# Heads' outputs transposed by the tensor engine instead of by DMA, and thirteen x tiles loaded ahead of the wait for the scatters

## What was changed

The DMA transposes are gone. TensorE transposes O[w] in four blocks, three windows later, in the first step of a window, after the weighted sum; ScalarE copies the 512 columns out in the next step, ahead of its exponential. The last window's turn comes in the expert stage, at chunk 1. The register load for the first expert's number moves ahead of the second chunk's transposes. The buffers of x and g tiles of the last stage change places, so that thirteen x tiles instead of ten are asked for before the wait for the scatters; the other three go between the loads of g.

```diff
-        x_t = [W[:, (t + 4) % 16 * 2048:((t + 4) % 16 + 1) * 2048].bitcast(F32) for t in range(NT)]
-        g_t = [W[:, 32768 + t * 1024:32768 + (t + 1) * 1024] for t in range(NT)]
+        x_t = [W[:, 8192 + t * 2048:8192 + (t + 1) * 2048].bitcast(F32) for t in range(NT)]
+        g_t = [W[:, (t + 40) % 48 * 1024:((t + 40) % 48 + 1) * 1024] for t in range(NT)]
...
+            if i == 0 and 0 <= u - 3 < NW:
+                piece["o", u - 3] = len(piece)
...
-                for w in (2 * T - 2, 2 * T - 1):
-                    if 0 <= w < NW:
-                        transpose_heads(w)
...
-            for t in range(10):
+            for t in range(13):
                 if t % 4 == 0:
                     E.wait_ge(s_z, 17 + t // 4)
                 load_xt(t)
...
             for t in range(NT):
                 load_gt(t)
-                if 4 <= t < 10:
-                    load_xt(t + 6)
+                if 3 <= t < 6:
+                    load_xt(t + 10)
...
+            def heads_transposes(w):
+                n = piece["o", w]
+                E.wait_ge(s_oev, 2 * w + 2)
+                E.wait_ge(*copied(n - 2))
+                for c in range(4):
+                    ins = E.transpose(psT[:, bank(n) + c * 128:bank(n) + (c + 1) * 128], O[w][:, c * 128:(c + 1) * 128], id_bf)
+                ins.then_inc(s_tr, 1)
...
                 if i % 2 == 0 and 0 <= u - 2 < NW:
                     weighted(u - 2, i // 2)
+                if i == 0 and 0 <= u - 3 < NW:
+                    heads_transposes(u - 3)
...
+                if T == 16 and s == 5:
+                    E.wait_ge(s_gidx, 1)
+                    chosen = load_choice(0)
                 if T == 16 and s in (3, 5):
                     ffn_transposes((s - 3) // 2)
 
-            E.wait_ge(s_gidx, 1)
-            chosen = load_choice(0)
...
+            def heads_copy(w):
+                n = piece["o", w]
+                E.wait_ge(s_tr, n + 1)
+                E.copy(out=OT[:, w * 512:(w + 1) * 512], in_=psT[:, bank(n):bank(n) + 512]).then_inc(s_tb[n % 2], 1)
...
+                if i == 1 and 0 <= u - 3 < NW:
+                    heads_copy(u - 3)
```

More of the change, by code:

```diff
@@ L181, in build_program @@
         s_oev = sem("s_oev")
-        s_ot = [sem("s_ot0"), sem("s_ot1")]
         s_oh = sem("s_oh")
@@ L217, in build_program @@
                 piece["x", T + 3] = len(piece)
+            if i == 0 and 0 <= u - 3 < NW:
+                piece["o", u - 3] = len(piece)
             if i >= 1 and 0 <= u - 1 < NW:
                 piece["p", u - 1, i - 1] = len(piece)
-        for c in range(NS):
+            if T == 16 and s in (3, 5):
+                piece["f", (s - 3) // 2] = len(piece)
+        piece["o", NW - 1] = len(piece)
+        for c in range(2, NS):
             piece["f", c] = len(piece)
@@ L265, in store_xn @@
                 E.dma_start(out=xn_d[(ch - 1) * 128:ch * 128, :], in_=xnbf[ch % 2]).then_inc(s_xw[ch % 2], 16)
[L267 to L272, removed]
             for ch in range(3):
@@ L560, in o_proj @@
                     E.wait_ge(s_wo_in, 16 * HB)
-                    E.wait_ge(s_ot[0], 16 * NT)
-                    E.wait_ge(s_ot[1], 16 * NT)
+                    E.wait_ge(*copied(piece["o", NW - 2]))
+                    E.wait_ge(*copied(piece["o", NW - 1]))
                 if t == 1:
@@ L619, in tensor_program @@
                     chosen = load_choice(c + 1)
+                if c == 1:
+                    heads_transposes(NW - 1)
                 if 1 <= c < NS - 1:
@@ L1026, in scalar_program @@
             for c in range(NS):
+                if c == 1:
+                    heads_copy(NW - 1)
                 ffn_silu(c)
```

## The computation

```
xn = layernorm(x)
q, k, v = xn @ Wq + bq, xn @ Wk + bk, xn @ Wv + bv
probs = softmax(q . k over the 256 keys around the token)
s = (probs . v, heads joined) @ Wo + bo
chosen = argmax(xn @ gate_w.T)
g = silu(xn + xn @ expert_w[chosen].T)
y = x + s * g
```

## Where the time went without the edit

| quantity | value |
|---|---|
| time, median of 3 runs | 432.07 us (430.55 to 433.55) |
| profiled execution | 432.99 us, span of the slowest core 431.4 us |
| spans of cores 0 to 7 | 420.3, 430.4, 419.0, 427.7, 431.0, 421.7, 431.4, 430.2 us |
| busy in the span: PE, DVE, ACT, POOL | 81%, 68%, 48%, 41% |
| DMA packets | 43,721, of which 19,985 under 512 B |
| chain that ended last | PE 49%, DMA 13%, DVE 12%, issue 10%, ACT 9% |

### One profiled run, no edit

How to read it: one execution, slowest core, us unless ns; L and a number is a source line. 1 busy time by engine, 2 the same in 40 slices (tenths; PEclk the granted TensorE clock), 3 DMA queues, 4 the chain that set the end, 5 groups by cost and what they waited for, 6 DMA issues and landing times.

```text
span 431.4 us, 11695 instructions; the slowest of 8 cores (419.0 to 431.4 us)
## 1 busy us (share of the span) xinstructions
PE 350.0 (81%) x3978; PEld 242.3 (56%) x3994; DVE 292.9 (68%) x521; ACT 205.5 (48%) x438; POOL 176.4 (41%) x128
## 2 busy tenths in 40 slices
PE   0547898788888788889887755899999999999990
PEld 0536676667776666667765534555555554445440
DVE  2546888788889588888898983444455353376386
ACT  1544777777787487777876554132222222000000
POOL 0024445315443353154432213056664622096384
PEclk9979999999999899999999985899999999999996
DMA  7980695994988949949798289348994579899974
GB/s 203 331 316 26 113 161 125 162 205 90 166 142 157 208 55 177 192 112 167 131 146 113 27 137 186 95 130 170 197 231 147 87 166 318 290 296 314 317 291 195
DMA packets 43721, 76.48 MB, mean 177 GB/s; under 512 B 19985, under 2 KB 20114, under 8 KB 43026
## 3 DMA queue, kind: packets, MB, share of 16 engines
q0 software_dynamic: 13152, 30.94, 39.4%
q1 hardware_dynamic: 27776, 36.22, 33.6%
q10 hardware_dynamic: 2738, 8.59, 5.7%
HBM read 71.80 MB, written 18.61 MB: 210 GB/s over the span
## 4 chain that ended last, share of the span: by engine, by line
PE 49%; DMA 13%; DVE 12%; issue 10%; ACT 9%; SPq 3%; DVEq 2%; another core or an unknown queue 1%; ACTq 0%; POOLq 0%
PE psA L551 18%; PE psB L441 10%; ACT PP L979 8%; PE psP L472 7%; DMA W<-g_d 6%; DVE nmx L672 6%; DMA W<-wq 5%; PE psA L455 4%; PE psP L526 3%; DMA g_d<-VO,QX 2%; PE psB L494 2%; PE psB L489 1%; PE psB L424 1%; PE psB L419 1%; SPq L296 1%
## 5 line engine op out<-in xcount | busy, mean ns | idle before, releaser
L979 ACT ACTIVATE PP<-psA,nmx 128x288 bf16<-128x288 f32 x256 | 112.9, 502 | 49.6 <-DVE nmx L672 48.6
L672 DVE TENSOR_REDUCE nmx<-psA 128x2 f32<-128x576 f32 x128 | 94.6, 749 | 12.7 <-PE psA L460 12.3
L321 POOL TENSOR_SCALAR QX<-X,stats,rstd 128x1024 bf16<-128x1024 f32 x14 | 52.9, 3781 | 111.1 <-ACT rstd L956 111.1
L551 PE MATMUL psA<-W,QX 128*128 x357 | 82.1, 379 | 1.7 <-issue 1.1
L441 PE MATMUL psB<-QX,W 128*128 128x128 bf16 x1024 | 69.5, 223 | 8.8 <-DVE W L652 4.8
L441 PEld LDWEIGHTS psB<-QX,W 128*128 128x128 bf16 x1024 | 61.0, 100 | 10.7 <-issue 10.6
L989 ACT COPY PP<-psP 128x768 bf16<-128x768 bf16 x64 | 52.0, 812 | 23.5 <-PE psP L472 19.8
L455 PE MATMUL psA<-KV,QX 64*128 64x288 bf16 x256 | 38.7, 294 | 25.2 <-ACT PP L979 22.8
L551 PEld LDWEIGHTS psA<-W,QX 128*128 128x128 bf16 x368 | 35.2, 98 | 39.1 <-issue 1.0
L472 PE MATMUL psP<-c_bf,PP 128*128 128x128 bf16 x576 | 51.0, 227 | 5.0 <-ACT PP L979 4.1
L393 POOL TENSOR_TENSOR W<-W 128x1024 f32<-128x1024 f32 x15 | 35.2, 2357 | 23.6 <-DVE W L837 23.5
(11 more groups left out here) (127 smaller groups left out, 481.1 us busy)
## 6 DMA issues: line engine op xcount, KB each, us to landing
W<-expert_t POOLq DMA_DIRECT2D x8, 2048.0 KB
W<-x_halo SPq DMA_DIRECT2D x20, 512.0 KB, 14.6
y<-W ACTq DMA_DIRECT2D x15, 512.0 KB, 9.2
X<-x_halo SPq DMA_DIRECT2D x14, 512.0 KB, 8.5
W<-wq SPq DMA_DIRECT2D x4, 1024.0 KB, 17.6
xn_d<-QX SPq DMA_DIRECT2D x16, 256.0 KB, 4.9
W<-g_d SPq DMA_DIRECT2D x16, 256.0 KB, 18.5
PP<-wo POOLq DMA_DIRECT2D x8, 256.0 KB
```

Of the source, the lines that this page charges most:

```text
L321: E.tensor_scalar(out=xnbf[ch % 2], in0=x_ch[ch], scalar1=stats2[:, (ch % 2) * 2:(ch % 2) * 2 + 1], scalar2=rstd[:, ch % 2:ch % 2 + 1], op ...
L551: ins = E.matmul(z[:, half * 512:half * 512 + 512], xT[c % 2][:, hb * 128:(hb + 1) * 128], w, start=(hb == 0), stop=(hb == HB - 1))
L672: E.reduce_max(nmx[:, (k % 4) * 2:(k % 4) * 2 + 2], psA[:, at:at + 1024].rearrange("p (a b) -> p a b", a=2)[:, :, 0:288], axis=AX, negate= ...
L979: ins = E.activation(out=P[w % 2][:, g * 1152 + i * 288:g * 1152 + (i + 1) * 288], in_=psA[:, at + g * 512:at + g * 512 + 288], func=AF.Ex ...
```

## Timing with the edit

Run time went up by 1.6%.

The change made the kernel slower: 440.23 us against 432.56 us (medians), a ratio of 1.0155, 95% interval 1.0078 to 1.0232. Repeated on another occasion beside the experiments, it was 1.0192 (1.0139 to 1.0246).

What follows compares the result with a forecast made beforehand. The prediction took attention to be bound by a loop of TensorE, VectorE and ScalarE, none always busy. Its terms summed as 432 + 6 (attention) - 6 (change of stage) - 1 (register load) - 4 (last stage) = 427 us, range 417 to 436.

Steps and rivals of the forecast that it cites:

- three x tiles moved ahead of the scatters' wait take 1.5 MB out of the stretch in which g lands: Last stage: moving these loads earlier relieves VectorE's waits for g; gain bounded by TensorE's own work, -4 us.
- The forecast of a better end: Last stage: VectorE's waits for g (3.99 us, then 0.80 us) and its late last tiles would improve, within -4 us.
- +6 us: Attention: two thirds of the added 9 us of TensorE charged; most of ScalarE's 17 us of copies vanish in idle time.
- the wait for the maximum: Attention: ScalarE idles 48.6 us before its exponentials; most of the added copy time was expected to vanish there.
- the slow cores win 6 us: Change of stage: without the 32 DMA transposes' traffic, waits for first gather and unknown queue shrink, -6 us.
- the 20.14 us that the prediction gave for the last four transposes: Change of stage: the last four DMA transposes were said to last 20.14 us on SyncE while slow cores wait.
- 1 us more off: Change of stage: the earlier register load takes perhaps 1 us off.
- The other side: Attention: copy delays each window's exponential, 0.5 us a window (16 us); the rest gives back 11; 437 us; slower: chance 0.18.

## Afterwards

### Why the prediction was wrong

The prediction said 427 us, 5 less than before; the kernel takes 440, some 8 more. **The main cause is the three x tiles that the change puts ahead of the loads of g, the experts' outputs that the last stage multiplies by.** With them, the first tile of g is multiplied 7.0 us after its load is issued instead of 3.4 (means of the cores), and TensorE, which needs the first tile's PSUM for the fifth, stands there for 5.7 us instead of 1.1. With ten tiles ahead again and all else as changed, the ratio to the kernel before fell from 1.0192 to 1.0050 (1.0006 to 1.0093). The thirteen tiles alone, with DMA transposes as before, took 438.8 and 442.6 us. Sixteen made that delay 12.0 us.

*The step that failed most: "three x tiles moved ahead of the scatters' wait take 1.5 MB out of the stretch in which g lands", for 4 us less.* They did not leave that stretch; the output projection and what follows it took 4.9 us more (70.6 us against 65.7). The x loads were asked for about 22 us before those of g, and DMA was already full then (a share of 1.01 between 360 and 370 us before, at 317 GB/s). At that rate ten tiles of 512 KB take 16.5 us and thirteen 21.5 (estimates), with gathers and scatters beside them; the prediction left this sum out.

The landings show it. In the kernel before, the last x tile ahead landed 0.6 us after the first load of g was issued; with thirteen tiles it was 5.8 us, with sixteen 11.0. Wherever it was still in flight for over 2 us, the first tile of g landed 0.6 to 1.9 us behind it (41 cores of eight executions). The last scatter, and with it the issue of g, also came about 1 us later, counted from the projection's first matmul (11.3 us against 10.2), so that TensorE's stop grew by 4.6 us in all. Asking for the first of the same thirteen tiles some 10 us earlier brought the last one's landing down to 1.7 us, the delay of g to 4.0, and the projection with what follows from 70.6 to 65.8 us, as before the change; the time came back only in part, to 436.2 and 437.1 us, as these loads then held up the last gathers. Asking for the three tiles by ScalarE's queue did not help (ratio 1.0179), so bytes count and not only the order in one queue.

The forecast of a better end was right in itself. Seven waits for g of 14.9 us in total became one of 7.5 on core 6, and the tail after the last matmul's start fell from 9.2 to 7.5 us. But these late waits were VectorE's, which works a tile in some 2.6 us and TensorE in 3.45, so that VectorE made up for most of them; the early one is TensorE's. TensorE's clock goes with it: in the 6.7 us after the stop it was granted 0.57 of full speed on core 6, mostly the level of 1.2 GHz, and 17 matmuls are recorded where there were 31. The Trainium skill ("TensorE: Matmul & The Clock Gate", Part 1) says that activity releases the throttle; the trace agrees, with a granted clock of 1.00 before the stop and 1.00 again from 389 us on. In the repeat all eight cores were granted 0.56 to 0.80 there, and all eight before 1.00; the projection grew by 6.6 us and the stop by 4.6, so some 2 us are left for the clock (an estimate: no run changes the clock alone).

The place of the danger stood in the profile of before: on core 6 the first multiply waited 2.11 us for g and the fifth tile 1.37 us for that multiply. Nothing was to spare at the head of the queue. The prediction read the late waits alone, which were on the chain that ended last.

*Attention, charged with "+6 us" for the added work on TensorE.* Right in kind, too high. TensorE was busy 7.4 us more within 200 us on core 6, ScalarE 12.1 us more, but the stage grew by about 2.2 us (226.6 us, the mean of six executions with the new transposes, against 224.3 of two with DMA transposes). A copy took 585 ns where 540 were forecast. The copies went into ScalarE's idle time, as the prediction said, but the wait for the maximum gave only 8.5 us of it, and the time before the older copies 10.0. TensorE's share was also mostly hidden, where two thirds were charged.

*The change of stage, where "the slow cores win 6 us" without the DMA transposes.* Wrong: from the routing table to the first expert it went from 19.9 to 19.2 us (means over the same two and six executions). The waits that were laid to the DMA transposes stayed when these were gone. First gathers were still waited for, for 8.3 to 10.3 us on three cores, and stops for an unknown queue of 4.17 and 5.58 us were still on two others. That both stood beside the transposes did not make these their cause. Nor were the 20.14 us that the prediction gave for the last four transposes one piece of work: that row merges four issues of about 1.2 us each, one for each window as it was ready, and they landed 2.4 to 10.8 us after their issues.

*The earlier load of the first expert's number, "1 us more off".* It is contained in those 0.7 us; the last window's transposes, put into the expert stage, cost about as much there (89.6 us against 88.8 on cores that weren't held up). Attention, change of stage and this add up to 2.3 us, and the kernel with ten tiles was slower by 0.5%, or 2.2 us. With the 4.9 us of the last stage that makes 7.2 of the 8 us.

*The other side.* The prediction named a slower end by attention, at 0.5 us a window. It was 0.07 (2.2 us over 32 windows); the slowdown came by a path that the prediction had entered as a gain.

What stays open: how much of the delay the order in the queue makes, since g always had at least ten x tiles ahead of it in its own; which traffic holds up the first gathers and makes the stops near 260 us; and why two cores of one execution, and three of another, lost 3 to 9 us in the expert stage.

### What to carry to other kernels

Loads that are moved ahead of a wait are not free when DMA is already full there: ask what is still in flight when the wait ends, and whether the first load behind it feeds the engine that sets the pace. A prefetch fills a gap only if it starts early enough to land before the urgent load is issued; count its bytes against the rate that the profile shows in that stretch. Waits at the end of a chain may be the ones that the slack absorbs, and a short wait at its head may be the one that has none.

### What was unexpected of the hardware

Taking out 32 DMA transposes, 17,400 packets, and 0.20 of the DMA share over the attention stage brought no gain that outweighed the work put in their place: attention and the change of stage together went from 244.2 to 245.8 us (means), and first gathers were still waited for. What the removal would bring by itself is not shown, since no run leaves out both kinds of transposes. Another queue did not keep three x tiles out of the way either: put into ScalarE's queue, they delayed the g loads of SyncE's queue to 5.6 us from issue to first multiply, against 3.5 without them and 7.0 in the same queue.
